# V stored by ky, its first chunk and the odd rows of T sent through GpSimd's DMA queue

## What was changed

V is laid out in DRAM by ky and then by unit, so each ky's store goes to one contiguous stretch, and a unit's load gathers 20 pieces. The 32 KB that unit 0 needs are sent from VS to UT by GpSimd's queue, with semaphores of their own (first_out), and z of unit 0 waits for these only. The next layer's weights are issued at u = 3, after unit 4's load, instead of before the loop. Rows r = 1 and 3 of U are stored into T by GpSimd, rows 0 and 2 by SyncE. The semaphores for free slots start from zero, with the first use not waiting.

```diff
-    vd = nc.dram_tensor("vd", (UNITS, MODES, 16, 512), F32, kind="Internal").ap()
+    vd = nc.dram_tensor("vd", (MODES, UNITS, 16, 512), F32, kind="Internal").ap()
...
                         sp.wait_ge(h_emptied, q * H_USES + 2 + H_AT[(layer, "cols", i, 0)] + ky % 2 + 1)
-                        slot = ky % V_SLOTS
-                        sp.dma_start(UT[4 * ky:4 * ky + 4, 0, :, :], VS[0:16, slot, :]).then_inc(vs_out[slot], 16)
-                        sp.dma_start(vd[:, ky, :, :], VS[:, slot, :]).then_inc(vs_out[slot], 16)
+                        sp.dma_start(vd[ky].rearrange("u x n -> (u x) n"), VS[:, ky % V_SLOTS, :]).then_inc(vs_out[ky % V_SLOTS], 16)
                 for slot in range(V_SLOTS):
-                    sp.wait_ge(vs_out[slot], (q * LAYERS + layer + 1) * (32 * MODES // V_SLOTS) + 32)
-                sp.sem_inc(first_in, 1)
-                sp.dma_start(UT[:, 1, :, :], vd[1].rearrange("k x n -> (k x) n")).then_inc(v_in[1], 16)
-                if layer + 1 < LAYERS:
-                    sp.wait_ge(mix_emptied, q * MIX_USES + 2 + MIX_AT[(layer, "mix", PAIRS - 1, 0)] + 1)
-                    load_weights(layer + 1)
+                    sp.wait_ge(vs_out[slot], (q * LAYERS + layer + 1) * (16 * MODES // V_SLOTS))
+                sp.dma_start(UT[:, 1, :, :], vd[:, 1]).then_inc(v_in[1], 16)
                 for u in range(UNITS + 2):
                     if 2 <= u + 1 < UNITS:
                         sp.wait_ge(z_filled, q * Z_USES + Z_AT[(layer, "z", u - 1, 3)] + 1)
-                        sp.dma_start(UT[:, (u + 1) % 2, :, :], vd[u + 1].rearrange("k x n -> (k x) n")).then_inc(v_in[(u + 1) % 2], 16)
+                        sp.dma_start(UT[:, (u + 1) % 2, :, :], vd[:, u + 1]).then_inc(v_in[(u + 1) % 2], 16)
+                    if u == 3 and layer + 1 < LAYERS:
+                        sp.wait_ge(mix_emptied, q * MIX_USES + 2 + MIX_AT[(layer, "mix", PAIRS - 1, 0)] + 1)
+                        load_weights(layer + 1)
...
-                        if not 0 <= n < 4 * UNITS:
+                        if not 0 <= n < 4 * UNITS or n % 2:
                             continue
...
         with pool.Fori(0, QUARTERS) as q:
+            for layer in range(LAYERS):
+                for ky in range(MODES):
+                    pool.wait_ge(h_emptied, q * H_USES + 2 + H_AT[(layer, "cols", ky // 2, 0)] + ky % 2 + 1)
+                    pool.sem_inc(pool_begun, 1)
+                    pool.dma_start(UT[4 * ky:4 * ky + 4, 0, :, :], VS[0:16, ky % V_SLOTS, :]).then_inc(first_out[ky % V_SLOTS], 16)
+                if layer == LAYERS - 1:
+                    continue
+                for v in range(UNITS):
+                    for r in (1, 3):
+                        pool.wait_ge(rows_emptied, q * ROWS_USES + 2 + ROWS_AT[(layer, "rows", v, r)] + 1)
+                        pool.sem_inc(pool_begun, 1)
+                        pool.dma_start(T[16 * v + r:16 * v + 16:4, :, :], U[:, r, :]).then_inc(u_out[r], 16)
...
-                        pe.wait_ge(first_in, q * LAYERS + layer + 1)
+                        for slot in range(V_SLOTS):
+                            pe.wait_ge(first_out[slot], (q * LAYERS + layer + 1) * (16 * MODES // V_SLOTS))
...
-                        act.wait_ge(vs_out[slot], (q * LAYERS + layer) * (32 * MODES // V_SLOTS) + 32 * ((2 * a + kyh) // V_SLOTS) + 32)
+                        if 2 * a + kyh >= V_SLOTS:
+                            for left in (vs_out[slot], first_out[slot]):
+                                act.wait_ge(left, (q * LAYERS + layer) * (16 * MODES // V_SLOTS) + 16 * ((2 * a + kyh) // V_SLOTS))
```

More of the change, by code:

```diff
@@ L190, in tower @@
     small_begun, high_made, x_split, coords_used = sem("small_begun"), sem("high_made"), sem("x_split"), sem("coords_used")
-    first_in = sem("first_in")
     v_in = [sem("v_in0"), sem("v_in1")]
     vs_out = [sem(f"vs_out{k}") for k in range(V_SLOTS)]
+    first_out = [sem(f"first_out{k}") for k in range(V_SLOTS)]
     u_out = [sem(f"u_out{r}") for r in range(4)]
+    pool_begun = sem("pool_begun")
     y_stored, y_free = sem("y_stored"), sem("y_free")
@@ L348, in _ @@
                         for r in range(4):
-                            pe.wait_ge(u_out[r], (q * FORWARD + layer) * (16 * UNITS) + 16)
+                            pe.wait_ge(u_out[r], (q * FORWARD + layer) * (16 * UNITS))
                     bank = claim()
@@ L442, in _ @@
                     act.wait_ge(rows_filled, q * ROWS_USES + ROWS_AT[stage] + 1)
-                    act.wait_ge(u_out[b], (q * FORWARD + layer) * (16 * UNITS) + 16 * a + 16)
+                    if a >= 1:
+                        act.wait_ge(u_out[b], (q * FORWARD + layer) * (16 * UNITS) + 16 * a)
                     act.activation(U[:, b, :], r_banks[ROWS_AT[stage] % 2][0:80, :], ACT.Copy).then_inc(rows_emptied, 1)
```

## What the kernel has to compute

```python
def _spectral_conv(x, w):
    x_ft = jnp.fft.rfft2(x, norm='ortho')
    out = jnp.einsum('bixy,ioxy->boxy', x_ft[:, :, :M1, :M2], w)     # M1 = M2 = 20
    out_ft = jnp.zeros((B, w.shape[1], H, W // 2 + 1)).at[:, :, :M1, :M2].set(out)
    return jnp.fft.irfft2(out_ft, s=(H, W), norm='ortho')
x = coords @ fc0_w + fc0_b
for sw, cw, cb in layers:                                            # 4 of them
    x = _gelu(_spectral_conv(x, sw) + einsum('bchw,oc->bohw', x, cw) + cb)
x = _gelu(x @ fc1_w + fc1_b) @ fc2_w + fc2_b
```

## Where the time went without the edit

| | |
|---|---|
| time, median of 3 runs | 3450.28 us (3439.91 to 3452.66) |
| profiled execution | 3449.4 us, its span 3447.7 us |
| TensorE (PE) busy | 2816.7 us, 82% |
| VectorE (DVE) busy | 1464.2 us, 42% |
| ScalarE (ACT) busy | 1109.9 us, 32% |
| GpSimd (POOL) busy | 86.1 us, 2% |
| mean granted TensorE clock | 0.872 of full speed |
| DMA queue q1 (SyncE's) | 126096 packets, 270.56 MB, 29.6% of the 16 DMA engines' span |
| DMA queue q0 (GpSimd's) | 4480 packets, 2.12 MB, 0.3% |

### One profiled run, no edit

How to read it: one execution, slowest core, us unless ns; L and a number is a source line. 1 busy time by engine, 2 the same in 40 slices (tenths; PEclk the granted TensorE clock), 3 DMA queues, 4 the chain that set the end, 5 groups by cost and what they waited for, 6 DMA issues and landing times. The chain is left out here.

```text
span 3447.7 us, 68673 instructions
## 1 busy us (share of the span) xinstructions
PE 2816.7 (82%) x26194; PEld 1767.0 (51%) x26194; DVE 1464.2 (42%) x2754; ACT 1109.9 (32%) x1772; POOL 86.1 (2%) x151
## 2 busy tenths in 40 slices
PE   6989797979797979797978897979788847676757
PEld 3647373536374735463736454646464425454444
DVE  2435262324353523242534332535343255665656
ACT  1323242523232425132424352324233423222222
POOL 0000000100000001000000010000000100000000
PEclk7899898968998989698989896989898978888888
DMA  5334343333344333433443334343433110000000
GB/s 132 92 93 125 104 110 97 73 94 97 94 120 115 101 91 79 104 86 101 112 118 98 93 78 105 85 119 97 119 89 94 33 44 1 6 0 6 0 3 3
DMA packets 130895, 277.00 MB, mean 80 GB/s; under 512 B 20400, under 2 KB 42432, under 8 KB 120848
## 3 DMA queue, kind: packets, MB, share of 16 engines
q1 hardware_dynamic: 126096, 270.56, 29.6%
q0 software_dynamic: 4480, 2.12, 0.3%
HBM read 113.23 MB, written 85.98 MB: 58 GB/s over the span
## 5 line engine op out<-in xcount | busy, mean ns | idle before, releaser
L439 ACT ACTIVATE X<-z_bank,conv_b 128x512 f32<-128x512 f32 x512 | 351.8, 687 | 861.1 <-PE z_bank L392 861.1
L392 PEld LDWEIGHTS z_bank<-pix_t,UT 80*128 80x128 f32 x4096 | 563.3, 203 | 90.9 <-issue 54.2
L392 PE MATMUL z_bank<-pix_t,UT 80*128 80x128 f32 x4096 | 591.2, 290 | 0.0
L499 DVE COPY XT<-p_bank 128x512 f32<-128x512 f32 x384 | 264.5, 691 | 499.7 <-PE p_bank L399 499.7
L390 PE MATMUL z_bank<-XS,conv_r 128*128 128x512 f32 x1152 | 380.6, 440 | 116.8 <-SPq L247 116.8
L477 DVE CAST XS<-X 128x512 fp32r<-128x512 f32 (+1 forms) x512 | 212.5, 415 | 452.5 <-ACT X L439 452.5
L404 PE MATMUL r_bank<-XT,rows_c 128*80 128x512 f32 x768 | 393.8, 600 | 2.0 <-DVE XT L499 2.0
L436 ACT ACTIVATE VS<-h_bank 128x512 f32<-128x512 f32 x320 | 187.0, 596 | 605.7 <-DMA vd<-VS 312.6
L375 PE MATMUL h_bank<-GT,cols_t 64*128 64x512 f32 x640 | 319.2, 720 | 56.0 <-ACT VS L436 47.8
L479 DVE TENSOR_TENSOR XS<-X,XS 128x512 fp32r<-128x512 f32 (+1 forms) x512 | 352.7, 689 | 17.5
L390 PEld LDWEIGHTS z_bank<-XS,conv_r 128*128 128x128 f32 x1152 | 196.1, 197 | 245.8 <-SPq L247 135.2
(11 more groups left out here) (176 smaller groups left out, 2132.5 us busy)
## 6 DMA issues: line engine op xcount, KB each, us to landing
vd<-VS SPq DMA_DIRECT2D x320, 256.0 KB
UT<-vd SPq DMA_DIRECT2D x112, 640.0 KB, 5.9
T<-U SPq DMA_DIRECT2D x384, 160.0 KB
W<-in_spec_w SPq DMA_DIRECT2D x128, 200.0 KB, 6.9
UT<-VS SPq DMA_DIRECT2D x320, 32.0 KB
XP<-in_x_pix SPq DMA_DIRECT2D x4, 1024.0 KB, 5.5
X<-in_x_planes SPq DMA_DIRECT2D x16, 256.0 KB, 9.5
tok<-Y POOLq DMA_DIRECT2D x128, 8.0 KB, 1.9
```

Of the source, the lines that this page charges most:

```text
L392: mm = pe.matmul(zb[:, 128 * r:128 * r + 128], UT[:, a % 2, r, 128 * b:128 * b + 128], pix_t[:, :], start=False, stop=(r == 3))
L439: act.activation(X[:, b, 4 * a:4 * a + 4, :], z_banks[Z_AT[stage] % 2][:, :].rearrange("p (r w) -> p r w", r=4), ACT.Gelu, bias=conv_b[:, ...
L499: copy = dve.tensor_copy(XT[:, a % 2, :, 128 * b:128 * b + 128], bank[:, :].rearrange("p (r n) -> p r n", r=4))
```

## Expected

It took TensorE to wait for a DMA, not an engine, at three places of each of 16 passes; 3450 - 88 (start of z) - 12 (mode products) = 3350 us, between 3280 and 3430.

## Timing with the edit

New time over old: 0.9738, so faster.

The changed kernel takes 3361.93 us (median of four runs; 3350.77 to 3368.57) against 3451.47 us: 0.9738 of the time before, 95% interval 0.9694 to 0.9782, or 89.5 us less. The forecast was 3350 us, in the range 3280 to 3430. How the two traces differ is not how the forecast had it.

The account below looks back on a forecast made before the run.

Parts of the forecast that it names:

- The mode products: Stage writing V: one SyncE store per ky instead of two frees VS slots sooner, saving 12 of 47.8 us waited.
- The start of z: Last VS to z: waiting only for GpSimd's 32 KB chunks takes 2.8 us, saving 5.5 us 16 times, 88 us.
- The weights: Next layer's weights, issued later: they have most of z to land, so nothing was counted.
- The odd rows of T: Start of the next layer, 105.1 us waited for T: same 640 KB per unit through two queues, nothing counted.
- The way to the slow side: UT's loads gather 2 KB pieces from 20 places; at 12 us instead of 5.9, about 3570 us; chance of slower 0.08.

Follow-up runs that it names:

- run 10: Not a label of a run: in the changed kernel the packets of UT's loads go 10 at a time instead of 16.

## Looking back

### Why the time came out near the forecast, and the parts did not

The forecast was 3350 us, faster; measured were 3362 us. The direction and the time were right. Of the parts, one came out a third smaller than forecast and for another reason, and two were badly sized, and those two nearly cancel.

**The main cause.** The kernel is 89.5 us faster because V is stored by ky. Each ky's 256 KB went to eight places in DRAM before and go to one stretch now, and the store runs with 16 packets in flight instead of 8. With the layout alone put back the changed kernel took 3454.8 us, 0.999 of the time before: everything else in the change nets to nothing, 43 us won before z starts (15 in the mode products, 28 at the start of z) against 51 us lost in z. What counts is the number of pieces, not their distance: with eight pieces only 34 KB apart the mode products took 45.9 us per pass, as slow as with eight pieces 640 KB apart (45.8 us); with 32 pieces 160 KB apart they took 37.8 us, as fast as with one stretch (38.4 us). The Trainium skill, in "DMA: Bandwidth & Descriptors", section "Why a DMA increments its semaphore by 16 and not by 1", says that a DMA runs on the largest number of engines up to 16 that divides the slowest dimension of both of its sides. The traces agree: 8 packets at a time for eight pieces, 16 for 32 pieces or 128 merged rows, and for the loads, whose sides are 20 pieces and 80 partitions, 10.

**The mode products (from a pass's first matmul to its last VS copy): 12 us forecast, 134 us measured.** This is the step that failed: "I take a quarter, 12 us, since the bytes stay". The bytes stayed, but the rate did not: in one pass's window the DMA moved 142 GB/s before and 179 GB/s after. Some 119 of the 134 us hang on the layout: with V by unit again the mode products took 732.8 us in all, against 747.8 before and 613.6 after. The line of TensorE's waits that I priced (47.8 us for VS) fell by 36 us and so held only a part of the wait. Much of the rest seems to have been hidden in TensorE's busy time: its "cols" matmuls fell from 319.2 to 229.2 us for the same work. Two signs were there before the run. ScalarE's own wait showed the stores openly in the profile of before:

```profile
ACT VS L436 <- DMA vd<-VS: 312.6, 214, 3.1
```

And a busy share of the DMA engines of 0.49, in a stage that waited for stores, asked to be explained. The share alone is no sign: it was 0.51 after, when next to nothing waited for the stores to the DRAM tensor. I had also put the relief down to one store instead of two in SyncE's queue. With both stores back in SyncE's queue, by ky, the kernel took 3353.0 us and the mode products 38.2 us per pass: the number of issues was not the limit.

**The start of z: 88 us forecast, 59 us measured.** I expected 8.3 us per pass to fall to 2.8, because z would wait for GpSimd's small chunks only, and not for all of V. The mean fell from 7.8 to 4.1 us, and for another reason. In the changed kernel all of V has landed 1.3 to 1.9 us before z starts, in every pass: waiting for all of V would have come out no later. What z waits for is GpSimd's last chunk, which landed 3.2 us after its issue in the median; with the chunks issued by SyncE instead, z started as early (4.0 us after the last VS copy). With V by unit again but the chunks through GpSimd, 6.0 us were left. So about half of this gain, 1.9 of 3.7 us per pass, belongs to the layout too; the other half came with the rest of the change, and no run takes that apart.

**The weights: nothing forecast, some 120 us lost.** "The later weights have most of z to land" looked at when they are needed, not at what they meet. In the middle of z each unit of 11.6 us already carries a 640 KB load and 640 KB of T; the 1.6 MB of weights delayed unit 4's load to 12 us and unit 5's to nearly 19 (in the pass looked at), and held up T's stores (ScalarE's wait for them rose from 17.4 to 107.0 us in all), and units 4 and 5 took some 17 us each. With the weights alone put back to the start of z, where T is not stored yet, the kernel took 3225.0 us, 137 us less, and z its old time (1687.8 us in all; 1687.5 before the change, 1809.9 after it). The gathering loads share in the loss: with V by unit but the weights at u = 3, z took 1738 us. With the weights in their early place they cost z nothing.

**The odd rows of T: nothing forecast, next to nothing measured.** With all rows back in SyncE's queue the kernel took 3341.9 us, 20 us less than the changed kernel, a difference on the edge of the noise: GpSimd's queue for these rows brought nothing here and may have cost a little.

**The way to the slow side** that I named, loads of UT in 2 KB pieces that take 12 us, misread the layout: each of the 20 places holds 32 KB in a row, and the loads' packets stayed at 8 KB. They do run 10 at a time instead of 16, and in the last layer, which neither loads weights nor stores T, a load took 6.5 us from its issue to its last packet instead of 4.3 (medians of 28). Units of 13 us hide that. Loads of about 12 us and more came about only for units 4 and 5, beside the weights.

So 3451 us, less 193 us up to the start of z, some 150 of them by the layout, plus about 122 us for the weights' new place, less 10 us elsewhere, makes 3370 us; the profiled execution from which the parts are read took 3368 us. My sum, less 88 and less 12, met the measured time by the luck of two errors that nearly cancel.

### What to carry to other kernels

For each large DMA count the pieces on its outermost dimension, on both sides; if a stage waits for such stores while the DMA engines' busy share stands near a half, as here, try to merge or split the outer dimension so that 16 divides it. Place a bulk load where the queue has room, not merely ahead of its deadline: the start of a stage, before the stage's own stores begin, was free here, and its middle cost 10 us per pass. When several parts are changed at once, undo them one by one: here the layout carried the gain, the weights' new place cost 137 us, and moving stores to GpSimd's queue brought nothing that the runs show.

### What the runs showed of the hardware that was not expected

- The number of pieces of a 256 KB store set its rate, wherever they lay: 8 packets in flight for eight pieces, 16 for one stretch or 32 pieces, worth 7 to 8 us of 46 per pass.
- Issue time on SyncE depends on the pattern too: the median was 320 ns for the store of one stretch (changed kernel), 523 ns for 32 pieces, 583 ns for eight close pieces, 604 ns for eight pieces 640 KB apart.
- A chunk of 32 KB from GpSimd's queue landed 3.2 us after its issue in the changed kernel, and in the run with eight close pieces, beside the slow stores, 5.4 us.
- After the waits inside a crowded unit of one pass the granted clock stood at its lower level, 1.2 GHz, for 10 us (314.6 to 324.8 us), and the next unit's work kept TensorE busy for 15.0 us instead of 11.4.
